# A recommendation tower: kernel head in another order, a second chunk of layer one taken in parts, and the MLP of three batch tiles in parts

### Which function is being tuned?

```python
z = einsum('bhd,bmd->bhmd', e, prev).reshape(b, h * m, d)   # prev = e, then cur of layer one
cur = relu(einsum('bpd,pn->bnd', z, W))                     # filter_0: 1024 x 128, filter_1: 4096 x 128
z = sum(concat([cur_1, cur_2], axis=1), axis=-1)            # 512 x 256
h = concat([z, dense_ctx], axis=1)                          # 512 x 272
h = relu(h @ W_top1 + b_top1)                               # 272 x 512
h = relu(h @ W_top2 + b_top2)                               # 512 x 256
y = h @ W_top3                                              # 256 x 1
```

### What was edited?

Products are made in four pieces instead of three, and chunk 1 of layer one is taken as three fp32r matmuls too: its product lies in cur_ps, ScalarE makes its upper part and VectorE its lower one. The places of the woven work are shifted. In the head, quarter 1 of filter_1's lower part goes from GpSimd to VectorE, VectorE's operations stand in another order, two memsets are gone, and TensorE gets ten extra matmuls whose output nobody reads. The MLP's weights are loaded late and parted in units 27 and 28; rows 0 to 383 of the MLP's first two layers run as fp32r matmuls on parts, the last tile's 128 rows apart from them in fp32.

```diff
+PRODUCTS = [(0, 1), (1, 2), (2, CHUNKS), (LAST, LAST + 1)]
+NPR = len(PRODUCTS)
+PARTED = 2
...
+WARM = (6, 4)
...
-AT_PERMUTE = [5, 12]
-AT_PRODUCT = [2, 5, 8]
-AT_LAYER1 = {9: 1, 11: 2, 13: 3, 16: 0, 18: LAST}
-AT_PART, AT_PART_F0 = 5, 6
-AT_HI5, AT_LO5, AT_HI, AT_LO, AT_Z1 = 10, 12, 20, 22, 23
-AT_TRANSPOSE, AT_EVACUATE, AT_COPY = 17, 17, 0
...
+AHEAD = (BT - 1) * P
...
+AT_PERMUTE = [8, 14]
+AT_PRODUCT = [2, 4, 9, 11]
+AT_LAYER1 = {13: 1, 14: 2, 16: 3, 17: 0, 20: LAST}
+AT_UPPER, AT_LOWER, AT_PART_F0 = [6, 5], 7, [3, 5]
+AT_HI5, AT_LO5, AT_HI, AT_LO, AT_Z1 = 13, 15, 22, 24, 25
+AT_TRANSPOSE, AT_EVACUATE, AT_COPY = 18, 19, 0
...
+DENSE_FROM, WEIGHTS_FROM = UNITS - 5, UNITS - 4
+AT_WT2, AT_WT1 = (UNITS - 5, (5, 20)), (UNITS - 4, (5, 20))
+AT_DENSE_UNIT = UNITS - 5
+AT_Z1_HI, AT_Z1_LO, AT_Z2T, AT_Z2T_HI, AT_Z2T_LO = 4, 8, 6, 12, 16
...
+            sp.dma_start(wt3_sb[:, :], wt3).then_inc(mlp_in, 16)
+            sp.dma_start(bt2_sb[:, :], bt2).then_inc(mlp_in, 16)
+            with sp.Fori(2, DENSE_FROM) as unit:
+                spread(unit)
...
+            with sp.Fori(DENSE_FROM, WEIGHTS_FROM) as unit:
                 spread(unit)
+            sp.wait_ge(permuted, 2 * BT + 2)
+            sp.dma_start(wt2_raw, wt2.rearrange("(k p) n -> p k n", p=P)).then_inc(wt_in, 16)
+            sp.dma_start(wt1_raw, wt1[0:2 * P, :].rearrange("(k p) n -> p k n", p=P)).then_inc(wt_in, 16)
...
+                sp.dma_start(wt1_d_raw[row:row + 1, :], bt1.rearrange("p (o m) -> o m p", o=1),
+                             allow_slow_non_contiguous=True).then_inc(dense_in, 16)
+            with sp.Fori(WEIGHTS_FROM, UNITS) as unit:
+                spread(unit)
...
-            pool.wait_ge(f1_hi_done, 2)
-            nc.gpsimd.tensor_tensor(f1_lo[:, quarter(1)], f1_raw[:, quarter(1)], f1_hi[:, quarter(1)].bitcast(f32),
-                                    ALU.subtract).then_inc(f1_split_pool, 1)
...
+                        if pair == 1 and unit == (BT - 1) * UPT - 1:
+                            nc.gpsimd.memset(dense_raw, 1.0).then_inc(dense_cleared, 1)
+                            nc.gpsimd.memset(wt1_d_raw, 0.0).then_inc(dense_cleared, 1)
+                        if last and pair == 1 and unit == AT_WT2[0]:
+                            pool.wait_ge(wt2_hi_done, 2)
+                            nc.gpsimd.tensor_tensor(wt2_lo[:, :, :], wt2_raw, wt2_hi[:, :, :].bitcast(f32),
+                                                    ALU.subtract).then_inc(wt2_lo_done, 1)
+                        if last and pair == 1 and unit == AT_WT1[0]:
+                            pool.wait_ge(wt1_hi_done, 2)
+                            for k in range(2):
+                                nc.gpsimd.tensor_tensor(wt1_lo[k][:, :], wt1_raw[:, k, :], wt1_hi[:, k, :].bitcast(f32),
+                                                        ALU.subtract).then_inc(wt1_lo_done, 1)
...
+                    pe.wait_ge(zq_hi_done[1], unit)
+                    pe.wait_ge(zq_lo_done[1], unit)
+                if c < PARTED:
                     pe.wait_ge(f0q_lo_done, 1)
-                    pe.wait_ge(zq_hi_done, unit)
-                    nc.tensor.matmul(cur_ps[:, :], f0q_hi[:, :], zq_hi[:, :], start=False, stop=False)
-                    nc.tensor.matmul(cur_ps[:, :], f0q_lo[:, :], zq_hi[:, :], start=False, stop=False)
-                    pe.wait_ge(zq_lo_done, unit)
-                    nc.tensor.matmul(cur_ps[:, :], f0q_hi[:, :], zq_lo[:, :], start=False, stop=False)
+                    pe.wait_ge(zq_hi_done[c], unit)
+                    nc.tensor.matmul(cur_ps[:, :], f0q_hi[:, c, :], zq_hi[c][:, :], start=(c == 1), stop=False)
+                    nc.tensor.matmul(cur_ps[:, :], f0q_lo[:, c, :], zq_hi[c][:, :], start=False, stop=False)
+                    pe.wait_ge(zq_lo_done[c], unit)
+                    nc.tensor.matmul(cur_ps[:, :], f0q_hi[:, c, :], zq_lo[c][:, :], start=False, stop=False)
                 elif c < LAST:
-                    part = [lo_c <= c < hi_c for lo_c, hi_c in PARTS].index(True)
-                    pe.wait_ge(products, unit * NP + part + 1)
+                    part = [lo_c <= c < hi_c for lo_c, hi_c in PRODUCTS].index(True)
+                    pe.wait_ge(products, unit * NPR + part + 1)
                     nc.tensor.matmul(cur_ps[:, :], f0[:, c, :], z[:, c, :],
-                                     start=(c == 1), stop=False)
+                                     start=False, stop=False)
                 else:
                     pe.wait_ge(lo5_done, unit + 1)
...
+            def keep_warm(n):
+                for _ in range(n):
+                    nc.tensor.matmul(y_flat[0], one_hot[0:PV, 0, 0:P], one_hot[0:PV, 1, :], start=True, stop=True)
+            keep_warm(WARM[0])
...
+            keep_warm(WARM[1])
...
+                        if unit == UNITS - 1 and q == AT_Z2T:
+                            pe.wait_ge(z2_reduced, BT)
+                            for i in range(BT - 1):
+                                last_z2t = nc.tensor.transpose(a_ps[:, i * P:(i + 1) * P], z2_all[:, i + 1, :], ident[:, :])
+                            last_z2t.then_inc(z2t_ready, 1)
...
-                        if unit == 0 and q == SPT // QUARTERS:
-                            pe.wait_ge(f1_split_pool, 1)
-                        if unit == 0 and q in (2 * SPT // QUARTERS, 3 * SPT // QUARTERS):
-                            pe.wait_ge(f1_split, q * QUARTERS // SPT)
+                        if unit == 0 and q < SPT and q % (SPT // QUARTERS) == 0:
+                            pe.wait_ge(f1_split, q * QUARTERS // SPT + 1)
...
             pe.wait_ge(dense_parted, 5)
+            pe.wait_ge(z1_lo_done, 1)
+            pe.wait_ge(wt1_lo_done, 2)
+            pe.wait_ge(z2t_lo_done, 1)
+            ahead, rest = slice(0, AHEAD), slice(AHEAD, BATCH)
             for m in range(MLP1 // P):
                 cols = slice(m * P, (m + 1) * P)
                 pe.wait_ge(macs, (BT - 1) * UPT * MACS_PU + MAC0 + HB * steps_of("V", UPT * STEPS - YB + m))
                 pe.wait_ge(scaled_done, (BT - 1) * UPT * SCALED_PU + SCALED0
                            + SUMS * steps_of("S", UPT * STEPS - YB + m))
+                nc.tensor.matmul(h1_ps[m], wt1_hi[:, 0, cols], z1_hi, start=True, stop=False)
+                nc.tensor.matmul(h1_ps[m], wt1_lo[0][:, cols], z1_hi, start=False, stop=False)
+                nc.tensor.matmul(h1_ps[m], wt1_hi[:, 0, cols], z1_lo, start=False, stop=False)
                 nc.tensor.matmul(h1_ps[m], wt1_dp[:, cols], dense_p[:, :], start=False, stop=False)
+                nc.tensor.matmul(h1_ps[m][:, ahead], wt1_hi[:, 1, cols], z2t_hi, start=False, stop=False)
+                nc.tensor.matmul(h1_ps[m][:, ahead], wt1_lo[1][:, cols], z2t_hi, start=False, stop=False)
+                nc.tensor.matmul(h1_ps[m][:, ahead], wt1_hi[:, 1, cols], z2t_lo, start=False, stop=True).then_inc(h1_ready, 1)
             pe.wait_ge(macs, MAC0 + UNITS * MACS_PU)
             pe.wait_ge(scaled_done, SCALED0 + UNITS * SCALED_PU)
+            pe.wait_ge(wt2_lo_done, 1)
+            for m in range(MLP2 // P):
+                cols = slice(m * P, (m + 1) * P)
+                for k in range(MLP1 // P):
+                    pe.wait_ge(h1_hi_done, k + 1)
+                    nc.tensor.matmul(h2_ps[m][:, ahead], wt2_hi[:, k, cols], h1_hi[:, k, :], start=(k == 0), stop=False)
+                    nc.tensor.matmul(h2_ps[m][:, ahead], wt2_lo[:, k, cols], h1_hi[:, k, :], start=False, stop=False)
+                if m == 0:
+                    pe.wait_ge(z2_reduced, BT + 1)
+                    nc.tensor.transpose(a_ps[:, rest], z2_all[:, BT, :], ident[:, :]).then_inc(z2t_ready, 1)
+            pe.wait_ge(z2t_copied, 1)
+            for m in range(MLP1 // P):
+                done = nc.tensor.matmul(a_ps[:, m * P:(m + 1) * P], wt1_raw[:, 1, m * P:(m + 1) * P], z2_t[:, :],
+                                        start=(m == 0), stop=(m == MLP1 // P - 1))
+            done.then_inc(h1_last_ready, 1)
+            for m in range(MLP2 // P):
+                for k in range(MLP1 // P):
+                    pe.wait_ge(h1_lo_done, k + 1)
+                    done = nc.tensor.matmul(h2_ps[m][:, ahead], wt2_hi[:, k, m * P:(m + 1) * P], h1_lo[:, k, :],
+                                            start=False, stop=(k == MLP1 // P - 1))
+                done.then_inc(h2_ready, 1)
             for m in range(MLP2 // P):
                 for k in range(MLP1 // P):
                     pe.wait_ge(h1_done, k + 1)
+                    done = nc.tensor.matmul(h1_ps[m][:, 0:P], wt2_raw[:, k, m * P:(m + 1) * P], h1_last[:, k, :],
                                             start=(k == 0), stop=(k == MLP1 // P - 1))
+                done.then_inc(h2_ready, 1)
+            pe.wait_ge(mlp_in, 16 * 2)
+            for part, (dst, h2) in enumerate(((cur_ps[0:1, ahead], h2_ahead), (a_ps[0:1, 0:P], h2_last))):
+                for k in range(MLP2 // P):
```

(172 more changed lines are left out.)

61 lines of the change are left out of this document (6 added, 55 removed).

### What did one profiled run look like?

How to read it: one execution, slowest core, us unless ns; L and a number is a source line. 1 busy time by engine, 2 the same in 40 slices (tenths; PEclk the granted TensorE clock), 3 DMA queues, 4 the chain that set the end, 5 groups by cost and what they waited for, 6 DMA issues and landing times.

```text
span 872.4 us, 14305 instructions
## 1 busy us (share of the span) xinstructions
PE 852.2 (98%) x3632; PEld 660.0 (76%) x3632; DVE 768.1 (88%) x2374; ACT 679.3 (78%) x2265; POOL 728.7 (84%) x407
## 2 busy tenths in 40 slices
PE   4799999999999999999999999999999999999998
PEld 3477777877777777777778777777777777787784
DVE  8799899888989888888988888899888989988883
ACT  7587778878777887778888777788877778787783
POOL 6649999888898999998898999999678778777872
PEclk9699999999999999999999999999999999999999
DMA  7451233221122333112323311232321122222000
GB/s 198 108 144 45 69 78 82 83 81 55 43 69 79 84 82 81 52 39 75 81 81 83 79 49 49 73 81 82 79 77 42 47 73 79 79 79 76 4 0 1
DMA packets 49703, 62.01 MB, mean 71 GB/s; under 512 B 11657, under 2 KB 24153, under 8 KB 49626
## 3 DMA queue, kind: packets, MB, share of 16 engines
q1 hardware_dynamic: 45580, 58.91, 24.6%
q0 software_dynamic: 3584, 1.84, 1.5%
q10 hardware_dynamic: 462, 0.38, 0.1%
HBM read 57.03 MB, written 4.07 MB: 70 GB/s over the span
## 4 chain that ended last, share of the span: by engine, by line
PE 97%; DVE 1%; ACT 1%; ACTq 0%; issue 0%
PE y_ps L566 27%; PE y_ps L567 27%; PE y_ps L572 27%; PE cur_ps L475 9%; PE cur_ps L479 1%; PE y_ps L613 1%; PE cur_ps L468 1%; PE cur_ps L469 1%; PE cur_ps L471 1%; PE cur_ps L531 1%; DVE scaled L904 0%; PE y_ps L596 0%; PE a_ps L495 0%; PE a_ps L458 0%; PE y_ps L604 0%; ACTq L302 0%
## 5 line engine op out<-in xcount | busy, mean ns | idle before, releaser
L763 ACT ACTIVATE scaled<-y_ps,x 128x128 f32<-128x128 f32 x2048 | 585.9, 378 | 114.6 <-PE y_ps L572 108.1
L982 DVE SCALAR_TENSOR_TENSOR scaled<-y_ps,x,scaled 128x128 f32<-128x128 f32 x2048 | 563.6, 342 | 80.7 <-PE y_ps L572 73.9
L419 POOL TENSOR_TENSOR scaled<-scaled 128x2048 f32<-128x2048 f32 (+2 forms) x192 | 529.4, 2757 | 83.4 <-DVE scaled L982 64.9
L566 PE MATMUL y_ps<-f_hi,cur_hi 128*128 128x512 f32 x1024 | 438.9, 429 | 0.6 <-ACT cur_hi L721 0.6
L572 PE MATMUL y_ps<-f_hi,cur_lo 128*128 128x512 f32 x1024 | 400.1, 391 | 0.0
L567 PE MATMUL y_ps<-f_lo,cur_hi 128*128 128x512 f32 x1024 | 399.8, 390 | 0.0
L566 PEld LDWEIGHTS y_ps<-f_hi,cur_hi 128*128 128x128 f32 x1024 | 192.3, 188 | 64.1 <-DVE scaled L982 16.8
L567 PEld LDWEIGHTS y_ps<-f_lo,cur_hi 128*128 128x128 f32 x1024 | 192.4, 188 | 58.1 <-issue 21.9
L572 PEld LDWEIGHTS y_ps<-f_hi,cur_lo 128*128 128x128 f32 x1024 | 192.2, 188 | 41.0
L387 POOL DMA_INDIRECT rows<-tbl,ids_all x112 | 109.6, 978 | 29.8 <-issue 19.5
L475 PE MATMUL cur_ps<-z,f 128*128 128x512 f32 x186 | 94.9, 591 | 0.0
(11 more groups left out here) (119 smaller groups left out, 298.4 us busy)
## 6 DMA issues: line engine op xcount, KB each, us to landing
b_rows<-xt_dram SPq DMA_DIRECT2D x248, 128.0 KB
a_rows<-xt_dram SPq DMA_DIRECT2D x124, 64.0 KB, 1.9
b_rows<-xt_dram SPq DMA_DIRECT2D x124, 64.0 KB
xt_dram<-xt SPq DMA_DIRECT2D x62, 64.0 KB
rows<-tbl,ids_all POOLq DMA_INDIRECT x112
scaled<-tbl SPq DMA_DIRECT2D x8, 140.0 KB
wt_sb<-wt SPq DMA_DIRECT2D x2, 512.0 KB, 4.5
scaled<-tbl SPq DMA_DIRECT2D x5, 112.0 KB
```

Source lines behind the costliest of these rows:

```text
L419: nc.gpsimd.tensor_tensor(t[:, :, 0:half, :], t[:, :, 0:half, :], t[:, :, n - half:n, :], ALU.add).then_inc(pool_chain, 1)
L566: nc.tensor.matmul(bank, hi, f1_hi[:, cols], start=True, stop=False)
L763: mul = nc.scalar.mul(scaled[:, (u % 2) * J + j, row + r, :], y_ps[step % YB][:, r, :], x_tiles[t % 2][:, u, j, h:h + 1])
L982: nc.vector.scalar_tensor_tensor(a, y_ps[step % YB][:, r, :], x_tiles[t % 2][:, u, j, h:h + 1], a, ALU.mult, ALU.add).then_inc(macs, 1)
```

### How fast was the old version?

| what | before |
|---|---|
| median of 3 runs, us | 874.31 (873.92 to 874.68) |
| profiled execution: own time / span, us | 874.21 / 872.4 |
| granted TensorE clock, mean | 0.99 |
| busy share PE / DVE / ACT / POOL | 98 / 88 / 78 / 84 % |
| chain that ended last: PE's share | 97 % |
| granted clock, 0 to 20 us / 20 to 40 us / from 40 us on | 0.97 / 0.60 / 1.00 |
| first and last layer-two matmul | 39.24 us / ends about 852.05 us |
| DVE idle ahead of its layer-two operation (L982), ended by PE | 73.9 us |
| ACT idle ahead of its layer-two operation (L763), ended by PE | 108.1 us |

### Did it help?

Faster: a run takes 0.83% less time than it did.

The changed kernel takes 866.99 us (median of 4 runs, 866.48 to 867.34) and the kernel before 874.19 us: a ratio of 0.9917 with a 95% interval of 0.9903 to 0.9931. It is 7.2 us faster.

What follows compares the result with a forecast made beforehand. TensorE, 98% busy, was taken to set the time, so removed matmul time shows if other engines keep up. 874.3 - 5.3 (parting) - 2.7 (head) - 3.0 (tail) + 0.5 (stalls) = 863.8 us, range 860.5 to 867.5.

Steps and rivals of the forecast that it cites:

- The head's term: Ahead of layer two: GpSimd's subtraction gone, quarter 0's moved earlier, layer one about 2 us sooner, with the clock 2.7 us gained.
- the MLP's: Tail: only 128 columns of the second layer come late, about 2 us, beside 1.4 us of lower parts; about 3 us gained.
- the parting's: Layer one's chunk 1: 0.86 us becomes 3 x 0.23 = 0.69 us, saving 0.17 us in each of 31 units, 5.3 us.
- the ring of six banks: Steady part: the ring covers VectorE's added work, at about 93 or 94% busy, with perhaps 0.5 us of stalls in all.
- its extra subtraction: VectorE in the steady part: one more subtraction, about 0.7 us, as part of the parting's price.
- up to 1.3 us from the clock: Head: the extra matmuls may lift the granted clock, 0.60 from 20 to 40 us, for part of it.
- The prediction's rival: VectorE's and ScalarE's work exceeds the ring's slack: TensorE stalls 0.7 us a unit, time about 885 us; chance of slower 0.06.

### Why was the prediction inside its range, and why two of its terms fell short?

The change made the kernel 7.2 us faster (874.19 to 866.99 us). The prediction said 863.8 us, 10.5 us faster, and 860.5 to 867.5 us as its range, so the time lies in it near its slow end. Three things bring the gain, and kernels between the two set them in a row. The new head alone gives 3.2 us (874.07 to 870.86 us); the prediction had 2.7 us. The MLP in parts with the shifted places of the woven work gives 0.8 us more (870.09 us); the prediction had 3.0 us. The second chunk of layer one as three fp32r matmuls gives the last 3.1 us (866.99 us); the prediction had 5.3 us less 0.5 us of stalls. The spans of the four profiles give 2.8, 1.2 and 3.1 us, so the border between the first two is not sharper than 0.4 us. The head's term was nearly right in sum, the MLP's was about 2 us too large and the parting's 1.7 us.

**The price of the parting.** The prediction took 0.86 us against 3 x 0.23 us, 0.17 us a unit, 5.3 us in 31 units. That is slightly low: an undisturbed unit went from 25.49 to 25.27 us, so 0.22 us, or 6.6 us over units 1 to 30.

**The step that failed: "I expect the ring of six banks to cover that, with perhaps 0.5 us of stalls in all".** Units 1 to 30 took 762.33 us, and 30 undisturbed ones would take 758.1 us: 4.2 us of disturbances, where the kernel before had 0.5 us (765.21 less 30 x 25.49). The prediction looked at VectorE's busy share, which it put at 93 or 94% (it came to 91%), and feared its extra subtraction. With that subtraction left out in all units but the first, the kernel took 866.41 us, hardly less. The cause is the order on ScalarE: it waits for VectorE's product of chunk 1 and makes two upper parts before it scales step 6, whose bank TensorE needs for step 12. Where an extra reduction had made VectorE late, ScalarE waited 1.50 us and TensorE's weight load waited 0.54 us for ScalarE. With the upper parts put two steps later, and nothing else, the kernel took 864.67 us and units 1 to 30 759.71 us. So 2.6 us of the 4.2 us hang on this order, and 0.5 us were there before. With chunk 1 back in plain fp32 the same units had 1.1 us of disturbances (765.83 less 30 x 25.49), so 0.6 us came with the shifted places and the MLP's work; 0.4 us of it is unit 30, 25.88 us there against 25.45 us with the head alone. Some 0.5 us is not explained. ScalarE is busy only 80% of the time; no share of busy time shows this wait.

**Head: predicted 2.7 us, 3.2 us with the head alone, and the mechanism was right.** The prediction expected layer one about 2 us sooner and up to 1.3 us from the clock. GpSimd's subtraction off the road of VectorE's cast (2.37 us to 0.22 us) and the new order let TensorE's first turn (its first matmul on the parts in cur_hi) start 2.62 us earlier (30.90 to 28.28 us). From there to layer two it took 6.81 us instead of 8.34 us, 1.53 us less; the granted clock from 28 to 32 us was 1.00 where it had been 0.50. Without the ten extra matmuls layer two starts 1.38 us later and the kernel takes 868.03 us, 1.04 us more. The page of the Trainium skill "TensorE: Matmul & The Clock Gate", Part 1, says that the gated clock has only the two states of 1.2 and 2.4 GHz; this trace agrees with 0.50 and 1.00 in whole stretches. The Trainium skill's "GPSIMD Engine Reference" lists in its specifications that GpSimd shares its SBUF interfaces with VectorE and contends with some of VectorE's instructions; the cast's 2.37 us beside GpSimd and 0.22 us without it agree with that.

**What the head's term left out: unit 0.** Layer two starts 4.15 us earlier, but unit 0 takes 27.94 instead of 25.68 us, so 1.9 us stay. The first product needs the rows that are stored to memory and loaded again, and it starts only 2.97 us earlier, behind 1.46 us of waiting. With the new head alone unit 0 took 26.63 us, so about 0.95 us of the loss belongs to the head. With chunk 1 plain and the new places it took 27.44 us. The last 0.5 us, with the parts, are within the scatter: in the changed kernel with the upper parts put later unit 0 took 27.10 us, and its first product started 0.32 us earlier. How much of the loss the load alone costs stays open: with unit 0's products and upper parts moved, it took 26.84 us, but it had begun 0.85 us later and the kernel's time (866.26 us) could not be told from the changed kernel's.

**Tail: predicted 3.0 us, measured 3.33 us behind unit 31, but with the places only 0.8 us (1.2 us by the spans) reach the kernel's time.** The second layer's 7.11 us shrank to 1.42 + 1.78 us on the chain, as expected. Here a second step failed: the prediction put the price of the shifted places at nothing. It shows in three spots: from the kernel with the new head alone to the one with the MLP and the places new too and chunk 1 plain, unit 0 grew by 0.81 us, units 1 to 30 by 0.62 us and unit 31 by 0.91 us (of 1.04 us in the changed kernel). In unit 31 it is what was put into the last units: three transposes that had stood in the tail, and VectorE's rest of the dense part, now in units 28 to 30. Step 1 starts 0.54 us late, waiting for VectorE's bank, and the transposes ahead of step 6 take 0.26 us. That VectorE's 0.82 us subtraction at the end of unit 30, new there, makes the first of the two is read from the order in the timeline; no run took it away.

The prediction's rival, a stall of 0.7 us in each unit and 22 us in all, did not come: most units have none.

### What carries over to other kernels?

When work is woven into an in-order engine's stream, ask at each place what that engine itself waits for there, and which of its later outputs the bottleneck needs next. Here a copy that waits for another engine stood ahead of a step that frees a bank, and putting it behind that step gave 2.3 us with no work removed. A gain ahead of a pipelined loop need not reach the end: look at the loop's first turn too, where here 0.95 us of the head's 3.8 us was given back. Judge a bottleneck's stalls by the distance of its starts, not by idle time between records that overlap.

### What was not expected of the hardware?

The granted clock in the head is not fixed by the program. With the same head and the same ten extra matmuls, the stretch from 20 to 24 us had 0.77 in the changed kernel's profile and 0.50 in that with the later upper parts, and the stretch from 28 to 32 us had 1.00 in both but 0.57 in that with unit 0's products moved. There layer two started at 35.94 us instead of 35.09 us. In the six profiles with this head and the ten matmuls it started between 35.09 and 35.94 us, and at 36.47 us without them. A head of this length should be compared by several runs, not by one profile.
